# Batch 0 of the first stage in another order on each engine, and the modulation weights loaded first

### What is the reference?

```python
B, T, HIDDEN = 4, 512, 512              # NUM_HEADS, HEAD_K, HEAD_V = 6, 64, 128
mod = (silu(c) @ wmod).reshape(4, 6, 1, -1)      # c: 4 x 512, wmod: 512 x 3072
sa, ca, ga, sb, cb, gb = (mod[:, i] for i in range(6))
ga, gb = (sign(g) * max(abs(g), 0.25) for g in (ga, gb))
h = layernorm(x) * (1 + ca) + sa
q, k, v = (silu(short_conv(h @ W, w4)) for W in (Wq, Wk, Wv))   # causal, 4 taps
beta = sigmoid(h @ Wb)
g = -exp(A_log) * softplus(h @ Wa + dt_bias)
o = gated_delta_rule(l2norm(q) * 64 ** -0.5, l2norm(k), v, g, beta)
o = rmsnorm(o) * norm_weight * silu(h @ Wg)
x = x + ga * (o @ Wo)
h = layernorm(x) * (1 + cb) + sb
x = x + gb * ((silu(h @ w_gate.T) * (h @ w_up.T)) @ w_down.T)
```

### What was edited?

`norm(n)` is cut into `scaled(i)` and `stats_of(n)`, `mod_row` into matmuls and a copy step (`mod_copy`), `mod_turn` into matmuls and a copy step (`mod_put`), and `split_w` into `high_of` (ScalarE) and `low_of` (VectorE), so that each engine's order is chosen apart. The loads begin with cT and the weights of modulation row 0, in two halves, ahead of x and the constants. Row 1's matmuls stand ahead of the transpose of tile 1. Three slices, (batch, k) = (0, 0), (0, 2) and (1, 0), are modulated, rounded and subtracted by VectorE alone; the other thirteen stay with ScalarE and GpSimd. The transposes and the modulation of batches 1 and 2 now follow the consumers of (0, 1) and (1, 0); those of batch 3 stay where they were. Tile i + 5 is loaded after `scaled(i)`, and the norms that stand between projections are placed differently.

```diff
+    def scaled(i):
+        step("scaled", i=i)
+        if i + 5 < 16:
+            step("load_x", n=i + 5)
+
+    def stats_of(n):
+        step("stats_of", n=n)
+
     def norm(n):
-        step("norm", n=n)
-        if 5 <= n + 3 < 16:
-            step("load_x", n=n + 3)
+        scaled(n - 2)
+        if n < 16:
+            stats_of(n)
 
...
-    def split_w(j):
+    def high_of(j):
         h = wh["n"] % wh["ring"]
         wh["n"] += 1
         step("split_w", j=j, h=h, free=wh["free"].get(h))
-        tick("a_whi")
-        tick("v_wlo")
+        return h
+
+    def low_of(j, h):
+        step("w_low", j=j, h=h, free=wh["free"].get(h))
         if j + 2 < NT1:
             step("load_w", j=j + 2)
+
+    def split_w(j):
+        h = high_of(j)
+        low_of(j, h)
         return h
 
-    pairs = {"n": 0, "free": [("a_mod", 16), ("a_mod", 16)]}
+    pairs = {"n": 0, "free": [("a_mod", 13), ("a_mod", 13)]}
...
 
-    norm(0)
-    norm(1)
+    stats_of(0)
     step("mod_row", r=0, bank=0)
-    norm(2)
+    step("mod_copy", r=0, bank=0)
+    stats_of(1)
+    scaled(0)
+    stats_of(2)
     step("turn_x", n=0)
-    norm(3)
+    step("mod_turn", r=0, bank=0)
+    step("mod_row", r=1, bank=1)
+    scaled(1)
+    stats_of(3)
     step("turn_x", n=1)
-    step("mod_row", r=1, bank=1)
-    norm(4)
+    step("mod_copy", r=1, bank=1)
+    scaled(2)
+    step("mod_turn", r=1, bank=1)
     step("turn_x", n=2)
-    norm(5)
+    hw = [high_of(0)]
+    scaled(3)
     step("turn_x", n=3)
-    hw = [split_w(0)]
+    stats_of(4)
     for r in (0, 1):
-        step("mod_turn", r=r, n=r, dst=r, bank=r)
+        step("mod_put", n=r, dst=r, bank=r)
         release(r, tick("v_turn"))
+    low_of(0, hw[0])
+    stats_of(5)
     mods(0)
     hw.append(split_w(1))
-    norm(6)
-    norm(7)
-    hw += [split_w(2), split_w(3)]
-    norm(8)
-    norm(9)
+    scaled(4)
+    hw.append(high_of(2))
+    stats_of(6)
+    low_of(2, hw[2])
+    scaled(5)
+    stats_of(7)
+    hw.append(high_of(3))
+    scaled(6)
+    stats_of(8)
+    low_of(3, hw[3])
+    scaled(7)
+    stats_of(9)
     step("load_cst")
     ahead = [project(hw[0], 0, 1)]
     tap = 0
     for b in range(4):
         for m in range(4):
-            if m == 0 and b < 3:
-                turn_x(b + 1)
-                mods(b + 1)
+            if (b, m) == (2, 0):
+                turn_x(3)
+                mods(3)
             if (b, m) == (3, 0):
                 wh["free"][0] = ahead[-1][1]
                 nxt = split_w(4)
@@ -387,8 +417,8 @@
             if m:
                 step("conv_y", j=m - 1, bank=i, done=t, tap=tap)
                 tick("a_conv")
-            if b < 2:
-                norm(4 * b + 10 + m)
+            for n in {(0, 0): (10,), (0, 1): (11, 12), (0, 2): (13,), (1, 0): (14, 15, 16, 17)}.get((b, m), ()):
+                norm(n)
             if m == 0:
                 step("ab", b=b, bank=i, done=t)
                 release(i, tick("v_ab"))
@@ -396,6 +426,9 @@
                 step("conv", j=m - 1, bank=i, done=t, b=b, tap=tap)
                 tap += 1
                 release(i, tick("v_tap", 3))
+            if (b, m) in ((0, 1), (1, 0)):
+                turn_x(b + 1)
+                mods(b + 1)
             if b == 3:
                 k_side(m)
         if b == 1:
...
 
 
+    def on_vector(b, k):
+        return (b, k) in ((0, 0), (0, 2), (1, 0))
+
+    def nth(b, k):
+        groups = [(b_, k_) for b_ in range(4) for k_ in range(4) if on_vector(b_, k_) == on_vector(b, k)]
+        return groups.index((b, k)) + 1
+
+    def modulated(b, k):
+        return sem("v_hf" if on_vector(b, k) else "a_mod"), nth(b, k)
+
+    def split_low(b, k):
+        return sem("v_hlo" if on_vector(b, k) else "p_lo"), nth(b, k)
+
     def unit(u):
...
                 e.wait_ge(sem("mod_mm"), r - 1)
+            if r == 0:
+                e.dma_start(wm[0][:, 0:2, :], wmod[:, 0:2, i * 512:(i + 1) * 512]).then_inc(sem("d_wmh"), 16)
+                e.dma_start(wm[0][:, 2:4, :], wmod[:, 2:4, i * 512:(i + 1) * 512]).then_inc(sem("d_wm0"), 16)
+                return
             e.dma_start(wm[r % 2][:, :, :], wmod[:, :, i * 512:(i + 1) * 512]).then_inc(sem(f"d_wm{r % 2}"), 16)
 
         def load_w(j):
@@ -1049,11 +1101,11 @@
         for st in plan:
             kind = st["kind"]
             if kind == "setup":
+                e.dma_start(cTt[:, :, :], cT).then_inc(sem("d_cT"), 16)
+                load_mod(0)
                 load_x(0)
-                e.dma_start(cTt[:, :, :], cT).then_inc(sem("d_cT"), 16)
                 e.dma_start(cs[:, 0:128], cst[:, 0:128]).then_inc(sem("d_id"), 16)
                 e.dma_start(cs[:, NX:NX + 104], cst[:, NX:NX + 104]).then_inc(sem("d_id"), 16)
-                load_mod(0)
                 load_x(1)
                 load_mod(1)
...
@@ -1246,7 +1303,7 @@
                     e.wait_ge(sem("d_id"), 32)
                 for k in range(4):
                     if n >= 4 and n % 4 == 0:
-                        e.wait_ge(sem("a_mod"), n - 4 + k + 1)
+                        e.wait_ge(*modulated(n // 4 - 1, k))
                     t = tr(bank(4 + k)[:, n % 4 * 128:n % 4 * 128 + 128], XN[n % 4][:, k * 128:k * 128 + 128], ident)
                 t.then_inc(sem("tr"), 1)
             elif kind == "proj":
@@ -1255,7 +1312,7 @@
                     e.wait_ge(*at_least(st["free"]))
                 e.wait_ge(sem("v_wlo"), st["wn"])
                 for k in range(4):
-                    e.wait_ge(sem("p_lo"), 4 * b + k + 1)
+                    e.wait_ge(*split_low(b, k))
                     t = mm3(bank(st["bank"]), WH[h][:, k, :], WL[h][:, k, :], Hhi[:, b, k, :], Hlo[:, b, k, :],
                             k == 0, k == 3)
                 t.then_inc(sem("proj"), 1)
...
-                    e.wait_ge(sem("v_aggr"), n + 1)
-                    stat(order[n], n, "a_st")
-            elif kind == "mod":
+                if n == 0:
+                    e.wait_ge(sem("d_id"), 32)
+                e.wait_ge(sem("v_aggr"), n + 1)
+                stat(order[n], n, "a_st")
+            elif kind == "mod" and not on_vector(st["b"], st["k"]):
                 b, k = st["b"], st["k"]
-                i = 4 * b + k
                 e.wait_ge(sem("tr"), 4 * b + 4)
-                if i == 0:
+                if b:
+                    e.wait_ge(*split_low(b - 1, k))
+                elif k == 1:
                     e.wait_ge(sem("v_turn"), 2)
-                if i >= 4:
-                    e.wait_ge(sem("p_lo"), i - 3)
                 act(HF[k][:, :], bank(4 + k), ACT.Identity, scale=modT[:, 1, k, b:b + 1],
                     bias=modT[:, 0, k, b:b + 1]).then_inc(sem("a_mod"), 1)
-                e.wait_ge(sem("a_mod"), i + 1)
+                e.wait_ge(*modulated(b, k))
                 act(Hhi[:, b, k, :], HF[k][:, :], ACT.Copy).then_inc(sem("a_hi"), 1)
...
                 n = st["n"]
-                if 2 <= n:
-                    i = n - 2
-                    u = order[i]
-                    e.wait_ge(sem("a_st"), 2 * i + 2)
-                    if i >= 4:
-                        e.wait_ge(sem("tr"), i - 3)
-                    ts(XN[i % 4][:, :], X[i % 5][:, :], mv[:, u, 0:1], rs[:, u:u + 1], ALU.subtract,
-                       ALU.mult).then_inc(sem("v_xn"), 1)
-                if n < 16:
-                    e.wait_ge(sem(f"d_x{n % 5}"), 16 * (n // 5 + 1))
...
                 e.tensor_copy(modn[:, r % 2, :], bank(st["bank"])).then_inc(sem("v_mod"), 1)
-            elif kind == "mod_turn":
+            elif kind == "mod" and on_vector(st["b"], st["k"]):
+                b, k = st["b"], st["k"]
+                hf, hi = HF[k][:, :], Hhi[:, b, k, :]
+                e.wait_ge(sem("tr"), 4 * b + 4)
+                if b:
+                    e.wait_ge(*split_low(b - 1, k))
+                elif k == 0:
+                    e.wait_ge(sem("v_turn"), 2)
+                ts(hf, bank(4 + k), modT[:, 1, k, b:b + 1], modT[:, 0, k, b:b + 1], ALU.mult,
+                   ALU.add).then_inc(sem("v_hf"), 1)
+                e.wait_ge(*modulated(b, k))
+                e.tensor_copy(hi, hf).then_inc(sem("v_hi"), 1)
+                e.wait_ge(sem("v_hi"), nth(b, k))
+                tt(Hlo[:, b, k, :], hf, hi.bitcast(f32), ALU.subtract).then_inc(sem("v_hlo"), 1)
+            elif kind == "mod_put":
...
-            if kind == "mod":
+            if kind == "mod" and not on_vector(st["b"], st["k"]):
                 b, k = st["b"], st["k"]
-                e.wait_ge(sem("a_hi"), 4 * b + k + 1)
+                e.wait_ge(sem("a_hi"), nth(b, k))
                 in_order()
```

More of the change, by code:

```diff
@@ L425, in late_mods @@
             step("mod_row", r=r, bank=4 + 2 * p, free=free)
+            step("mod_copy", r=r, bank=4 + 2 * p)
             if r < 4:
@@ L434, in late_mods @@
             else:
-                step("mod_turn", r=r, n=1 + r // 2, dst=1 + r // 2, bank=4 + 2 * p, free=free)
+                step("mod_turn", r=r, bank=4 + 2 * p, free=free)
```

(59 more changed lines are left out.)

### What does the profiler show before the change?

How to read it: one execution, slowest core, us unless ns; L and a number is a source line. 1 busy time by engine, 2 the same in 40 slices (tenths; PEclk the granted TensorE clock), 3 DMA queues, 4 the chain that set the end, 5 groups by cost and what they waited for, 6 DMA issues and landing times.

```text
span 1099.1 us, 18622 instructions
## 1 busy us (share of the span) xinstructions
PE 1044.1 (95%) x7356; PEld 843.5 (77%) x7356; DVE 627.4 (57%) x986; ACT 377.8 (34%) x691; POOL 212.1 (19%) x166
## 2 busy tenths in 40 slices
PE   3899999999888999999989999999999999999998
PEld 2686667777677888888777787888888888888886
DVE  3778354999884677787766333333333433434356
ACT  3567465354445333333455112121121212122110
POOL 0332100011014545544331000000000000004191
PEclk8899999999899999999999999999999999999999
DMA  6503336736629465666622000010010100001223
GB/s 199 181 30 115 71 65 164 220 97 185 104 60 225 94 144 131 160 163 143 209 74 77 1 1 30 29 34 25 1 58 1 58 1 30 29 1 67 77 77 115
DMA packets 153399, 97.35 MB, mean 89 GB/s; under 512 B 93536, under 2 KB 130656, under 8 KB 153184
## 3 DMA queue, kind: packets, MB, share of 16 engines
q1 hardware_dynamic: 153312, 96.16, 32.0%
HBM read 64.67 MB, written 31.46 MB: 87 GB/s over the span
## 4 chain that ended last, share of the span: by engine, by line
PE 76%; DVE 12%; issue 4%; ACT 3%; DMA 2%; SPq 2%; POOL 0%; DVEq 0%; ACTq 0%
PE ps L1206 72%; DVE t L1795 5%; DVE t L1887 3%; ACT t L1523 3%; PE ps L1214 3%; DVE t L1800 1%; PE ps L1406 1%; DMA t<-in_x 1%; SPq L1086 1%; DMA t<-scrA 1%; SPq L1143 1%; DVE t L1875 1%; DMA t<-scrU 0%; DVE t L1805 0%; DVE t L1987 0%
## 5 line engine op out<-in xcount | busy, mean ns | idle before, releaser
L1206 PE MATMUL ps<-t,t 128*128 128x512 f32 (+6 forms) x6488 | 990.3, 337 | 37.2 <-DMA t<-in_wmod 8.6
L1206 PEld LDWEIGHTS ps<-t,t 128*128 128x128 f32 (+4 forms) x6488 | 785.3, 166 | 218.5 <-issue 38.8
L1795 DVE TENSOR_TENSOR t<-ps,t 128x512 f32<-128x512 f32 (+4 forms) x306 | 208.2, 700 | 257.4 <-PE ps L1206 242.9
L1523 ACT ACTIVATE t<-t 128x512 fp32r<-128x512 f32 (+7 forms) x342 | 190.8, 579 | 327.3 <-DVE t L1795 202.3
L1795 DVE TENSOR_TENSOR t<-t,t 128x512 fp32r<-128x512 f32 (+16 forms) x209 | 164.9, 794 | 116.2 <-ACT t L1523 104.4
L1523 ACT ACTIVATE t<-ps 128x512 f32<-128x512 f32 (+5 forms) x202 | 108.9, 551 | 313.7 <-PE ps L1206 304.9
L2265 POOL TENSOR_TENSOR t<-t,t 128x512 f32<-128x512 f32 x16 | 22.2, 1390 | 375.2 <-DVE t L1795 373.1
L1887 DVE SCALAR_TENSOR_TENSOR t<-ps,t,t 128x511 f32<-128x511 f32 (+2 forms) x108 | 80.3, 747 | 9.0 <-ACT t L1523 6.2
L1214 PE MATMUL ps<-t,t 128*128 128x128 f32 (+1 forms) x388 | 56.8, 280 | 12.2 <-DVE t L1800 9.8
L1214 PEld LDWEIGHTS ps<-t,t 128*128 128x128 f32 (+1 forms) x388 | 43.5, 143 | 25.7 <-DVE t L1800 14.5
L1523 ACT ACTIVATE t<-ps,t 128x512 f32<-128x512 f32 (+2 forms) x96 | 56.9, 621 | 17.8 <-PE ps L1214 9.1
(11 more groups left out here) (49 smaller groups left out, 232.4 us busy)
## 6 DMA issues: line engine op xcount, KB each, us to landing
scrU<-t SPq DMA_DIRECT2D x60, 256.0 KB, 3.0
t<-in_wf SPq DMA_DIRECT2D x16, 768.0 KB, 4.1
t<-scrU SPq DMA_DIRECT2D x32, 288.0 KB, 4.8
t<-in_wmod SPq DMA_DIRECT2D x6, 1024.0 KB, 6.8
t<-scrU SPq DMA_DIRECT2D x32, 192.0 KB, 3.5
t<-in_W SPq DMA_DIRECT2D x19, 256.0 KB, 2.9
t<-in_x SPq DMA_DIRECT2D x16, 256.0 KB, 4.3
t<-in_x SPq DMA_DIRECT2D x32, 128.0 KB, 2.8
```

The lines of the kernel that those rows point to most:

```text
L1206: return e.matmul(o, l, r_, start=start, stop=stop, skip_group_check=True)
L1523: return e.activation(o, i, f, **kw)
L1795: return e.tensor_tensor(o, a, b, op)
```

### How long did it take before?

| what | before |
|---|---|
| median of 3 runs | 1102.63 us (1102.19 to 1105.66) |
| profiled execution | 1100.91 us, span 1099.1 us |
| mean granted TensorE clock | 0.988 |
| busy, PE / DVE / ACT / POOL | 1044.1 / 627.4 / 377.8 / 212.1 us |
| chain that ended last, by engine | PE 76%, DVE 12%, issue 4%, ACT 3%, DMA 2% |
| one BATCH_NORM_STATS2 on DVE, 128x512 | 689 ns, 32 of them |
| one matmul of the main group, mean | 337 ns, 6488 of them |

### Did it help?

Run time stayed within half a per cent, down by 0.17%.

The changed kernel takes 1100.11 us (median of 20 runs, 1097.53 to 1103.57); the kernel before, run 20 times in all, 1101.95 us (1100.15 to 1105.66). The ratio is 0.9983, with a 95% interval of 0.9975 to 0.9992: a gain of 1.8 us where 7.5 us were forecast, 0.1 us outside the range of 1091 to 1100 us. The two profiled executions differ by less than the spread of either kernel, so their spans (1099.1 us before and 1099.9 us after) don't show the gain; the first 65 us of their traces show where a lead is won and lost.

A forecast was written before the change was run, and what follows sets the result against it. TensorE was taken as the bound behind the first 60 us, where it waits; about 5 plus up to 6 us, 11 us earlier, less VectorE's give-back, left 7.5 us: 1102.6 - 7.5 = 1095.1 us, range 1091 to 1100.

The forecast's parts named there:

- Step 1: Modulation and first projection: earlier row 0 weights and row 1 matmuls start the first projection about 5 us earlier.
- Step 2: TensorE from 32.0 to 38.95 us: projections 1 and 2, ahead of tiles 4 to 7's transposes, save up to 6 us.
- Step 3: VectorE, from 19 us on: added slices make batch 1's slice 0 ready only at 41 us, leaving 7 to 8 us.
- The rival that fell: Batches 0 and 1: overfull VectorE holds TensorE, ending 3 us slower at 1105.5 us; slower by over 0.3%: chance 0.04.

The follow-up runs named there:

- run 20: Not a label: part of "run 20 times in all", said of the kernel before, unchanged, which took 1101.95 us.

### Why was the prediction wrong?

A gain of 7.5 us was forecast, 1.8 us were measured (1101.95 to 1100.11 us, ratio 0.9983, interval 0.9975 to 0.9992). The direction was right only because the earlier front won more than the moved transposes lost; I had counted the move as a gain.

**The main cause.** The change brings the first projection 6.3 us forward and gives most of it back by where it puts the transposes and the modulation of batches 1 and 2. With only these put back where they were, ahead of projection 1 of the batch before, the kernel took 1092.39 us, 7.7 us less than the changed kernel. The same move alone on the kernel before made it slower, 1105.92 against 1102.42 us (ratio 1.0033, interval 1.0021 to 1.0045).

**Step 1, the front: right, and somewhat undersized.** I put the gain of the earlier loads and the earlier row 1 of the modulation at about 5 us at the first projection. It starts at 20.48 us instead of 26.78 us, 6.3 us earlier.

**Step 2, filling the hole behind the first projection, "up to 6 us more": wrong, and the step that failed.** The step said that the projections now ahead of the transposes of tiles 4 to 7 fill the hole of 6.9 us in which these stood. I took the hole from the trace of before, where TensorE waits 4.25 us (0.61 + 3.03 + 0.61) for these tiles and spends the rest on their transposes, which the move puts elsewhere and does not save. The waits belong to the late front. With the front early and the transposes and modulation left in their old place, TensorE waits only 1.6 us there (0.43 + 1.19), because those tiles are normalised earlier too. So the move could win about 2 us in this place, and I counted up to 6; over the whole kernel it lost 7.7 us. When the fourth projection ends, at 35.90 us, the changed kernel is indeed some 12 us ahead (an estimate: before, it ends near 48 us, at three quarters of the 12.31 us in which four are done from 38.95 us on), but that lead is borrowed: the modulated slices of batch 1, which the kernel before has ready by then (GpSimd's last subtraction ends at 46.71 us), have not been begun.

**Step 3, what is given back: named, and sized too low.** The forecast of 7.5 us hangs on the projection that needs batch 1's slices: it ended at 51.3 us before, I had it end near 44 us, and let TensorE run on at full pace from there. It ended at 46.49 us (12 matmuls from 41.77 us, in 4.72 us), a lead of 4.8 us and not of over 7; at the transposes of batch 3 the lead is 2.7 us. I had VectorE's slice of batch 1 ready at 41 us; it was ready at 41.6 us, as it took 3.07 us beside GpSimd's subtractions (38.55 to 41.62 us) and not the 1.8 us that I gave it. The wait was in the sum, by the time of the slice: it is 5.87 us, in which TensorE has nothing to do, since one projection of 2.98 us stands between the end of the transposes (33.17 us) and the first use of the slices, where three stood before. Two things were not in the sum. The clock falls: after the wait TensorE did 9 matmuls in 3.7 us at a granted clock of 0.50, and the next 15 in 3.7 us at 1.00; the 24 took 7.45 us where at full clock they take 5.6 us, a loss of about 1.9 us. This agrees with the Trainium skill, TensorE: Matmul & The Clock Gate, section "Part 1: The HAM clock gate", which has the idle engine at 1.2 GHz and the busy one at 2.4 GHz. And I never looked at batch 2, which has the same fault: its first projection starts late and goes at the pace of GpSimd's subtractions, with waits of 0.34, 0.47 and 0.46 us; giving the transposes and modulation of batch 2 alone their old place brought 2.0 us (1098.14 us), those of batch 1 alone 4.4 us (1095.69 us).

The sum closes on one stretch. From the first projection to the transposes of batch 3, TensorE takes 37.0 us before, 40.6 us in the changed kernel and 33.8 us with the transposes put back; its waits in it are 4.25, 7.47 and 1.97 us. So the lead goes from 6.3 us to 6.3 - 3.6 = 2.7 us in the changed kernel, and to 9.5 us with the transposes back, which is close to that kernel's 9.7 us in the timed runs (1102.14 to 1092.39 us).

**The last microsecond.** Of the lead of 2.7 us (3.0 us some microseconds later), 2.05 us are left at 190 us, where TensorE waits for the last tap of a convolution in both kernels, 1.32 us before and 2.10 us after:

```profile
192.27 2.12 PE L1206 MATMUL ps<-t,t 128*128 128x512 f32 x8 [1.32 <-DVE t L1887]
```

```profile
190.22 4.06 PE L1258 MATMUL ps<-t,t 128*128 128x512 f32 x16 [2.10 <-DVE t L1956]
```

The first row is of the kernel before, the second of the changed one. That is close to the 1.8 us of the timed runs, but the agreement is not shown by the traces: the profiled execution of the changed kernel ends 0.8 us later than the one before (spans 1099.9 and 1099.1 us), so between 190 us and the end these two executions drift apart by more than the lead. Why VectorE is not as far ahead at 190 us as TensorE was not tried.

**The rival that fell.** That VectorE, with three slices more, has too much to do in any order: with the transposes put back it does the same work, 14.55 us of the 15 us from 30 us on, and TensorE is busy for all 15. Taking the third slice from VectorE saved 0.7 us (1099.37 us), and moving two norms behind the modulation 0.4 us, less than the runs can tell (1099.68 us, 1097.38 to 1101.57). Order costs more than load here.

**What stays open.** The move does two things at once: it leaves less TensorE work between the transposes of a batch and its first projection, and it puts the modulation behind norms and a convolution in the order of VectorE and ScalarE. With the transposes and modulation in their old place, VectorE began the slice right behind the transposes and had it ready 2.0 us later (30.21 to 32.21 us), less than the one projection of 2.98 us; in the changed kernel it began 5.4 us behind them (33.17 and 38.55 us). So one projection might have been enough for this slice, had nothing stood ahead of it on VectorE. Only the two norms were moved by themselves; no run moved the convolution, so the shares of the two are not shown.

### What carries over to other kernels?

Don't add a hole of the old trace to a gain that moves what made the hole: ask first how long the hole is once the other half of the change is in. When work of the next stage is put later to let this stage run on, count the TensorE work left between its start and its first use (here 3 projections became 1, 2.98 us against the 8.5 us until the slice was ready), and what other work stands ahead of the stage on the engines that serve it (here 5.4 of the 8.5 us); and look at every stage that has the same pattern, not at the first alone. A change of several parts that comes out near zero is worth taking apart: one part here was worth 9.7 us with the other undone (1102.14 to 1092.39 us).

### What did the runs show of the hardware that was not expected?

A 128x512 cast to fp32r on VectorE took 0.43 us with GpSimd idle and 1.27 us while GpSimd subtracted, and VectorE's subtraction with two inputs in SBUF 0.69 and 1.64 us. The slice took 3.8 us beside GpSimd with the two norms moved (37.14 to 40.91 us), and 2.0 us with GpSimd idle, in the run with the transposes and modulation of both batches put back. The rows of that run:

```profile
30.21 0.81 DVE L1853 TENSOR_SCALAR t<-ps,t 128x512 f32<-128x512 f32 x1
31.05 0.43 DVE L1900 CAST t<-t 128x512 fp32r<-128x512 f32 x1
31.52 0.69 DVE L1848 TENSOR_TENSOR t<-t,t 128x512 fp32r<-128x512 f32 x1
...
32.25 4.85 POOL L2241 TENSOR_TENSOR t<-t,t 128x512 fp32r<-128x512 f32 x3 [9.38 <-ACT t L1577]
```

GpSimd begins at 32.25 us, when the slice is done. In the changed kernel the cast beside GpSimd took 0.57 us: it began at 39.38 us, and the first of GpSimd's subtractions ended at 39.67 us. The Trainium skill, SBUF — State Buffer, section "Who interferes with whom", says that a VectorE instruction with two SBUF inputs contends with a GpSimd instruction that reads SBUF, and that casts can contend too; these numbers agree. A slice on VectorE beside three on GpSimd was thus dearer here than its time alone.

The lower clock also took a gain back: with two norms moved, the wait was 1.1 us shorter (4.73 against 5.87 us), but the stretch at 0.50 after it was 5.2 us of work instead of 3.7 us, and nothing was left of it.
